# Moving the router and the first images' expert work into the last attention slots

**Profiler page.** How to read it: one execution, slowest core, us unless ns; L and a number is a source line. 1 busy time by engine, 2 the same in 40 slices (tenths; PEclk the granted TensorE clock), 3 DMA queues, 4 the chain that set the end, 5 groups by cost and what they waited for, 6 DMA issues and landing times.

```text
span 594.8 us, 13543 instructions
## 1 busy us (share of the span) xinstructions
PE 510.7 (86%) x4494; PEld 425.8 (72%) x4494; DVE 381.4 (64%) x667; ACT 339.0 (57%) x544; POOL 333.4 (56%) x463
## 2 busy tenths in 40 slices
PE   2993888999999999999999997883566789999996
PEld 2692677778777787777877776562466788888885
DVE  6485546667777878777887787563246545665653
ACT  1200233377676776667766774625726558788771
POOL 8020224277777877778777774524365464756760
PEclk9896989999999999999999998987779989999998
DMA  8400023378578676786766855604042334444421
GB/s 247 167 2 0 1 53 63 55 126 129 111 116 128 108 118 112 110 133 107 114 113 106 129 125 104 97 28 169 1 161 90 106 100 144 149 141 159 141 71 36
DMA packets 75347, 62.02 MB, mean 104 GB/s; under 512 B 7296, under 2 KB 70832, under 8 KB 75312
## 3 DMA queue, kind: packets, MB, share of 16 engines
q1 hardware_dynamic: 74464, 61.37, 48.1%
q10 hardware_dynamic: 848, 0.19, 0.2%
HBM read 23.52 MB, written 4.19 MB: 47 GB/s over the span
## 4 chain that ended last, share of the span: by engine, by line
PE 61%; ACT 15%; DVE 9%; issue 8%; POOL 3%; DVEq 2%; ACTq 1%; POOLq 0%
PE PO L1316 6%; PE PM L1201 4%; PE S L1293 4%; PE PM L1396 4%; PE S L1266 4%; PE PM L1203 4%; PE PM L1202 4%; ACT S L823 3%; PE S L1262 3%; PE PO L1228 2%; PE S L1277 2%; PE S L1247 2%; PE S L1282 2%; ACT hN L812 2%; PE S L1297 2%
## 5 line engine op out<-in xcount | busy, mean ns | idle before, releaser
L494 POOL TENSOR_SCALAR_AFFINE_SELECT PT<-PT 128x512 f32<-128x512 f32 x128 | 78.6, 638 | 69.1 <-ACT PT L766 69.1
L766 ACT ACTIVATE PT<-S 128x1536 f32<-128x1536 f32 x64 | 92.7, 1449 | 11.7 <-PE S L1297 10.9
L1064 DVE TENSOR_REDUCE mx<-S 128x4 f32<-128x1024 f32 x64 | 76.8, 1200 | 28.4 <-PE S L1266 28.4
L509 POOL TENSOR_TENSOR wL<-farena,wH 128x1024 fp32r<-128x1024 f32 x16 | 35.3, 2204 | 47.1 <-ACT wH L786 47.1
L1316 PE MATMUL PO<-PT,Va 128*32 128x256 f32 (+1 forms) x1024 | 55.8, 336 | 4.0 <-POOL PT L494 4.0
L452 POOL TENSOR_TENSOR QR<-QF,QB 128x512 f32<-128x512 f32 x32 | 37.1, 1158 | 38.9 <-ACT QB L723 38.6
L1040 DVE RECIPROCAL SC<-SC 128x256 f32<-128x256 f32 x32 | 55.6, 1738 | 0.9 <-DMA SC<-OS 0.8
L1128 DVE TENSOR_TENSOR gL<-S,gH 128x512 fp32r<-128x512 f32 x32 | 22.0, 691 | 52.0 <-ACT gH L827 52.0
L1293 PE MATMUL S<-QK 98*128 98x256 bf16 x256 | 39.6, 278 | 10.4 <-ACT PT L766 10.2
L823 ACT ACTIVATE S<-S,farena 128x256 f32<-128x256 f32 x64 | 25.8, 441 | 39.6 <-PE S L1203 39.6
L1067 DVE TENSOR_REDUCE mx<-S 128x4 f32<-128x512 f32 x64 | 43.5, 679 | 5.4 <-PE S L1282 5.4
(11 more groups left out here) (197 smaller groups left out, 1555.9 us busy)
## 6 DMA issues: line engine op xcount, KB each, us to landing
QK<-QB SPq DMA_DIRECT2D x192, 128.0 KB, 3.9
farena<-in_wx SPq DMA_DIRECT2D x16, 515.0 KB, 3.6
farena<-in_wx SPq DMA_DIRECT2D x16, 512.0 KB, 3.7
hN<-in_x SPq DMA_DIRECT2D x8, 512.0 KB, 9.5
AU<-OS SPq DMA_DIRECT2D x32, 128.0 KB, 3.9
SC<-OS SPq DMA_DIRECT2D x32, 128.0 KB, 3.6
out_h<-farena SPq DMA_DIRECT2D x16, 256.0 KB, 2.2
QK<-mB SPq DMA_DIRECT2D x64, 4.0 KB
```

Source lines behind the costliest of these rows:

```text
L494: pool.affine_select(out=v, in_=v, compare_op=ALU.is_ge, fill=0.0, base=0, pattern=[[0, GH], [1, P]], channel_multiplier=-1).then_inc(s_se ...
L766: nc.scalar.activation(PT[:, g, :], S2[:, :], ACT.Exp, scale=float(D) ** -0.5).then_inc(s_exp, 1)
L1064: dve.tensor_reduce(m[:, 1, :], S1[:, 0:1024].rearrange("p (h q) -> p h q", h=GH), AX, ALU.max).then_inc(s_mx, 1)
```

**Starting point.**

| | before |
|---|---|
| time, median of 3 | 596.28 us |
| the profiled execution | 596.58 us |
| its span | 594.8 us |
| PE busy | 510.7 us (86%) |
| DVE busy | 381.4 us (64%) |
| ACT busy | 339.0 us (57%) |
| POOL busy | 333.4 us (56%) |

**Reference program.**

```python
h = tok(x)                                   # 16 images, 256 x 256: Haar levels, reweighted, merged
h = h + attn(layernorm(h))                   # one causal attention per image, 16 heads of 16
h = h + ffn(layernorm(h))

def attn(x):                                 # per image
    q, k, v = heads(x @ W1 + b1)
    w = softmax(causal(q @ k.T / 4))
    return (w @ v) @ Wp + bp

def ffn(hs):                                 # per image
    last = hs[:, -1, :]                      # the last row alone chooses the expert
    sel = argmax(gelu(last @ Wp1 + bp1) @ Wp2 + bp2)
    g = gelu(hs @ W1[sel] + b1[sel])
    return hs + 0.3 * ((g @ W2[sel] + b2[sel]) @ Wo + bo)
```

**Modification.** The first router's steps move to slots 18 to 25 (the loop ends at slot 15). The memory is laid out anew: the GELU outputs, the down-projection's outputs and the final rows lie over the Q/K ring, the weights beside it. The loads of the first three experts are issued by halves behind slots 26 to 30. Statistics, normalised rows, transposes and weight splits of images 0 and 1 go into slots 26 to 31, the first up-projection into slots 30 and 31; one low part moves from GpSimd to VectorE. The preparation of the output bias moves from the router's first step to slot 30. The second router's steps are spread over images 2 to 5.

In the order of the diff, the functions named after and middle are those of GpSimd, of the queue that issues transfers, of ScalarE (middle stands ahead of a slot's second exponential), of VectorE and of TensorE.

```diff
+        gH, gL = late("gH", FT * S), late("gL", FT * S)
+        rH, rL = late("rH", CH * S), late("rL", CH * S)
+        fin = late("fin", TT * E, F32)
+        behind = late("behind", 512, F32)
         wH = late("wH", CH * FF + FT * E)
         wL = late("wL", CH * FF + FT * E)
-        gH, gL = late("gH", FT * S), late("gL", FT * S)
-        rH, rL = late("rH", CH * S), late("rL", CH * S)
...
-        LOOP0, LOOPS = 4, 5
+        LOOP0, LOOPS = 4, 3
         ROUTE0 = LOOP0 + 4 * LOOPS
+        ROUTER = {18: 0, 19: 1, 20: 2, 22: 3, 24: 4, 25: 5}
...
             for u in range(ROUTE0, UNITS - 1):
                 body(u, u // 2, u, 0)
-                router(0, u - ROUTE0)
+                if u in ROUTER:
+                    router(0, ROUTER[u])
+                after(u)
...
+            def after(u):
+                if u == 26:
+                    deviation(0, 0)
+                if u == 27:
+                    deviation(1, 1)
+                if u == 29:
+                    split_1(1, 1)
+                if u == 30:
+                    deviation(2, 0)
...
+            def after(u):
+                if u == 26:
+                    sp.wait_ge(f_idr, 16)
+                    load_1(0, 0, expert(0))
+                if u == 27:
+                    load_1(1, 1, expert(1))
+                    load_2(0, 0, expert(0))
+                if u == 28:
+                    load_2(1, 1, expert(1))
+                if u == 30:
+                    load_1(2, 0, expert(2))
...
+            def middle(u):
+                if u == 28:
+                    split_1(0, 0, 0)
+                if u == 29:
+                    ffn_base(0, 0)
+                    split_1(1, 1, 0)
+                if u == 30:
+                    ffn_base(1, 1)
+                    biases(0, 0, 0)
+                if u == 31:
+                    split_2(0, 0, 0)
+            def after(u):
+                if u == 27:
+                    ffn_xn(0, 0)
+                if u == 28:
+                    act.wait_ge(s_d, UNITS)
+                    act.wait_ge(s_v, B)
+                    ffn_xh(0, 0)
+                    ffn_xn(1, 1)
+                if u == 29:
+                    ffn_xh(1, 1)
...
+            def after(u):
+                if u == 26:
+                    ffn_in(0, 0)
+                if u == 27:
+                    ffn_in(1, 1)
+                if u == 28:
+                    dve.wait_ge(s_d, UNITS)
+                    dve.wait_ge(s_v, B)
+                    ffn_xt(0, 0)
+                    dve.wait_ge(f_h1, 1)
+                    tt_(wL[0][:, W1_], WX[0][:, W1_], wH[0][:, W1_], ALU.subtract).then_inc(f_l1, 1)
+                if u == 29:
+                    ffn_xt(1, 1)
+                if u == 30:
+                    ffn_in(2, 0)
+                    output_parts()
...
+                if isinstance(u, int) and u in (UNITS - 2, UNITS - 1):
+                    pe.wait_ge(s_mx, UNITS * 4)
+                    ffn_up(0, 0, 0, (0, 1) if u == UNITS - 2 else (2, 3))
                 if unit_ok(u):
                     scores_exp(u, k, 1)
-                if isinstance(u, int) and u == UNITS - 1:
-                    pe.wait_ge(s_mx, UNITS * 4)
-                    pe.wait_ge(s_ms, UNITS)
-                    ffn_up(0, 0, 0)
...
+            def after(u):
+                if u == 28:
+                    pe.wait_ge(s_qa, UNITS * 2)
+                    pe.wait_ge(s_va, B)
+                    pe.wait_ge(s_h2, 13)
+                    pe.wait_ge(f_lge, 1)
+                    ffn_tr(0, 0)
+                if u == 29:
+                    pe.wait_ge(s_h2, 14)
+                    ffn_tr(1, 1)
             slots(pe, slot, router, after)
+            last_slot(slot, UNITS - 1)
+            pe.wait_ge(s_exp, UNITS * 2)
+            ffn_up(1, 1, 0)
+            pe.wait_ge(s_h2, B - 1)
+            ffn_tr(2, 0)
+            pe.wait_ge(s_os, UNITS)
+            ffn_down(0, 0)
+            last_slot(slot, UNITS + 1)
             pe.wait_ge(s_ms, UNITS)
-            ffn_tr(0, 0)
-            last_slot(slot, UNITS - 1)
-            pe.wait_ge(s_h2, B - 1)
-            pe.wait_ge(s_os, UNITS)
-            pe.wait_ge(s_exp, UNITS * 2)
             pe.wait_ge(f_wo, 1)
-            ffn(0, 0, 0)
-            last_slot(slot, UNITS + 1)
+            ffn_y(0, 0)
+            ffn_down(1, 1)
+            ffn_up(2, 0, 1)
+            ffn_y(1, 1)
             pe.wait_ge(s_h2, B)
-            ffn(1, 1, 0)
-            for step, out_of_pm in ((2, f_lte), (3, f_gae)):
-                router(1, step)
-                pe.wait_ge(out_of_pm, 2)
-                ffn(step, step % 2, 1)
-            router(1, 4)
+            ffn(2, 0, 1)
+            ffn(3, 1, 1, (2, 3))
+            pe.wait_ge(f_gae, 2)
+            ffn(4, 0, 2, (4,))
             pe.wait_ge(f_lge, 2)
-            images(pe, ffn, B - 1, done=4)
+            ffn(5, 1, 2)
+            images(pe, ffn, B - 1, done=6)
```

More of the change, by code:

```diff
@@ L168, in tower @@
         W1_, W2_ = slice(0, CH * FF), slice(CH * FF, CH * FF + FT * E)
-        FARENA = ARENA - 2 * (2 * FT * S + 2 * CH * S) - 2 * CH * E
+        FARENA = ARENA - 2 * 2 * (CH * FF + FT * E) - 2 * CH * E
         farena = ctx.enter_context(nc.sbuf_tensor("farena", [P, FARENA], F32))
@@ L179, in tower @@
         WB = [carve(FT + CH) for _ in range(2)]
-        fin = [carve(TT * E) for _ in range(2)]
         wo_sb = carve(CH * E)
@@ L317, in tower, with slots @@
         FIRST, LAST = -3 * UPI, UNITS + 1
-        LOOP0, LOOPS = 4, 5
+        LOOP0, LOOPS = 4, 3
         ROUTE0 = LOOP0 + 4 * LOOPS
         NR = B // 2
-        def slots(eng, body, router):
+        ROUTER = {18: 0, 19: 1, 20: 2, 22: 3, 24: 4, 25: 5}
+        SETTLED = {2: 20, 3: 22, 4: 24}
+        def slots(eng, body, router, after):
             for u in range(0, LOOP0):
@@ L535, in ffn @@
                     split_1(n + 2, b)
[L537 to L540, removed]
+            def after(u):
[7 more added lines that the diff above has]
+                    deviation(2, 0)
+            slots(pool, slot, router, after)
             last_slot(slot, UNITS - 1)
+            split_2(0, 0)
             last_slot(slot, UNITS)
-            split_2(0, 0)
-            split_1(1, 1)
             normalise(UNITS + 1, B, UNITS + 1)
-            ffn(0, 0, 0)
-            deviation(3, 1)
+            split_2(1, 1)
+            split_1(2, 0)
+            ffn(1, 1, 0)
             router(1, 1)
-            pool.wait_ge(f_lrs, 2)
-            split_2(2, 0)
-            split_1(3, 1)
             for n in range(2, 4):
@@ L628, in router, with expert, load_1, load_2 @@
                     sp.dma_start(idxr[:, part_ * NR:(part_ + 1) * NR], idx8[:, part_, 0:1]).then_inc(f_idr, 16)
[L629 to L634, removed]
+                    if part_ == 1:
+                        sp.wait_ge(f_idr, 16 * 2)
+            def expert(n):
                 e = sp.value_load(idxr[0:1, bass.ds(n, 1)], min_val=0, max_val=NX - 1)
-                src = wx[bass.ds(e, 1)].rearrange("o p c -> (o p) c")
+                return wx[bass.ds(e, 1)].rearrange("o p c -> (o p) c")
+            def load_1(n, b, src):
                 need_sp(f_l1, n - 1)
                 sp.dma_start(WX[b][:, W1_], src[:, W1_]).then_inc(f_wx1[b], 16)
+            def load_2(n, b, src):
                 need_sp(f_l2, n - 1)
@@ L643, in load_expert @@
                 sp.dma_start(WX[b][:, CH * FF:WX_W], src[:, CH * FF:WX_W]).then_inc(f_wx2[b], 16)
+            def load_expert(n, b):
+                src = expert(n)
+                load_1(n, b, src)
+                load_2(n, b, src)
+            def after(u):
[9 more added lines that the diff above has]
+                    load_1(2, 0, expert(2))
             def store(n, b):
@@ L654, in ffn @@
                     load_expert(n + 3, 1 - b)
-            slots(sp, slot, router)
+            slots(sp, slot, router, after)
             for u in (UNITS - 1, UNITS):
                 last_slot(slot, u)
-            load_expert(2, 0)
+            load_2(2, 0, expert(2))
             ffn(0, 0, 0)
             router(1, 0)
-            for n in range(1, 4):
+            for n in range(1, 5):
                 ffn(n, n % 2, n // 2)
             router(1, 5)
-            ffn(4, 0, 2)
-            with sp.Fori(2, (B - 4) // 2) as it:
+            for n in range(5, 7):
+                ffn(n, n % 2, n // 2)
+            with sp.Fori(3, (B - 4) // 2) as it:
                 for i in (1, 2):
@@ L723, in slot @@
                     nc.scalar.copy(QB[:, odd, :, 0, :], QF[:, odd, :, :]).then_inc(s_hi, 1)
+                if isinstance(u, int):
+                    middle(u)
                 if unit_ok(u):
@@ L736, in slot @@
                 if isinstance(u, int) and u == UNITS - 1:
-                    act.wait_ge(s_p2, UNITS * 2)
-                    split_1(1, 1, 0)
-                    ffn_gelu(0, 0)
+                    ffn_gelu(0, 0, (0,))
                 if unit_ok(u):
@@ L766, in exponential @@
```

(122 more changed lines are left out.)

**After the run.** Faster: a run takes 5.5% less time than it did.

The changed kernel takes 563.02 us (median of four runs, 561.2 to 567.29) against 596.22 us before: a ratio of 0.9451, interval 0.939 to 0.9513, 33.2 us less. The forecast was 577 us with a range of 566 to 588, so the direction held, and the forecast gain of 19 us was not much more than half of the 33 us that came.

A forecast was written before the change was run, and what follows sets the result against it. TensorE was taken to bound the kernel nearly everywhere except where attention hands over to expert work. Three quarters of 22.3 us there, 17 us, plus 2 us for the second router gave 577 us, 8 in 10 between 566 and 588.

The forecast's parts named there:

- TensorE bounds the kernel, except at the seam, which is a chain of short steps: Where attention ends and expert work begins, 400 to 440 us, no engine is full and TensorE idles 19.65 us; elsewhere TensorE bounds.
- No matmul is removed; waiting and clock are won: From 400 to 440 us, the gain was to come from idle TensorE time and low clock, with every matmul kept.
- 22.3 us of idle time and low clock are to be won at the seam, a quarter of it is paid back, so 17: From 400 to 440 us: 17.4 us idle plus 4.9 us low clock, three quarters counted because the last units' chain stays.
- 2 us for the second router: In the expert stage, hanging the second router's steps behind longer TensorE work was to win 2 us.
- The first router comes earlier: In attention's slots, the router was to come six slots earlier; no separate size was given.
- Rival: slots 26 to 30 grow by some 5 us each: Moved pieces delay the last units' exponentials and maxima in in-order queues, giving about 610 us; slower had chance 0.08.

**Why the prediction was right in direction and too small.**

**The main cause of the outcome is the place of the first images' expert work.** With that work put back behind slot 30, the third expert's load and the order of the first three images with it, and the rest of the change kept, the kernel took 584.89 us and not 563.02: 21.9 us by the medians, 23.9 us by the traces from unit 18 on, of the 33. Where it stands ahead of the last unit, that unit's exponential waits for the second image's normalised rows, and TensorE is busy 4.68 and 2.76 us of two ten-microsecond windows at half clock; spread over slots 26 to 31, the last unit's output follows the one before after 8.00 us and not 24.04. (Times from unit to unit run, in one trace of each kernel, between the copies of their outputs out of PSUM, the memory that the matmuls write; those to an image run to the first instruction of its final rows. Unit 18 lies ahead of all moved work, unit 31 is attention's last.)

- *TensorE bounds the kernel, except at the seam, which is a chain of short steps.* Right about the seam, but it was not the only exception: before, TensorE was busy 6.53 us of 10 from 350 to 360 us, and 37.59 of the 47.99 us from image 0 to image 4. In the kernel before, moving only the second image's normalised rows behind the last unit's exponential brought that exponential 5.7 us closer (589.18 us), so it did stand in that chain.
- *No matmul is removed; waiting and clock are won.* Right. The same 4,494 matmuls were busy 510.7 us before and 500.4 after; the rest of the 35.7 us by which the trace became shorter (594.8 to 559.1) is less idle time.
- *22.3 us of idle time and low clock are to be won at the seam, a quarter of it is paid back, so 17.* This is the larger miss. The 22.3 us came near: unit 30 to 31 and unit 31 to image 0's rows took 21.5 us less with the moved work than without. The quarter was not paid. The argument was that the last units' own chain stays and that VectorE and ScalarE would have more to do inside it. With the moved work units 26 to 30 took 39.38 us, without it 38.23: 1.15 us were paid back. The rows fit this, without showing it to be the reason: from 380 to 400 us before, VectorE was busy 5.74 and 6.45 us and ScalarE 4.46 and 4.13 of each ten, and the up-projection fell into TensorE's own waits. The window was also cut too short at its end: besides the stretches up to image 0's rows, the placement brought another 3.6 us from image 0 to 4 (42.17 to 38.57 us).
- *2 us for the second router.* Mis-sized too, though by how much is open. Put back alone it lengthened the stretch from image 0 to image 4 by 7.1 us in the trace (45.67 and not 38.57), with three waits of TensorE on the router's results, 5.8 us together, where the changed kernel has one of 2.7, and a lower clock around them. The medians differ by 3.7 us (566.75 and 563.02), and the runs of the two overlap.
- *The first router comes earlier.* It was named and given no term. Done alone in the kernel before, it shortened the trace by 2.9 us from unit 18 on: 5.2 us of a stall at unit 25 to 26 were won, 3.85 us paid in the slots that carry it now, and the remaining 1.6 us came behind unit 26. The median fell by 5.5 us, to 590.27. The stall stood in the profile of before, outside the stretch that was read.
- *Rival: slots 26 to 30 grow by some 5 us each.* They did not: from unit 26 to unit 30 it took 39.57 us before, 39.38 after, and 38.23 with the moved work put back.

Put together from the traces, 23.9 us for the placement and 7.1 for the second router leave 2.0 of 33.0 for the rest, and the first router alone gave 2.9. By the medians the two are 21.9 and 3.7 of 33.2 us and leave 7.6, where the first router alone gave 5.5. The runs undo or do one part at a time, so that these add up is no proof that they don't act on each other. Of the placement's share, letting the first weights' low parts, and with them the third expert's load, come only where the old memory layout would have allowed them cost 6.8 us by the trace (570.11 us).

The lower clock is a part of both larger terms: on the same number of matmuls TensorE was busy 506.9 us with the first images' work put back and 503.3 us with the second router put back, and 500.4 in the changed kernel. From 410 to 420 us the granted clock was 0.50 before, where TensorE was busy 2.37 us of ten, and 1.00 after, where it was busy 9.75. The Trainium skill, "TensorE: Matmul & The Clock Gate", section "What's actually happening", says that the array runs at 1.2 GHz unless recent activity has released the gate. The traces agree.

**What to carry to other kernels.**

Where one stage hands over to the next, look for small preparations of the next stage that stand ahead of the last stage's work in an in-order queue, and spread them over the slots before, while engines off the critical path have room; then give the matmul engine a block of the next stage to fill the last units' waits. Price such a hand-over by everything idle around it and by the clock that returns with it, and, as far as this one case goes, take a discount for crowded queues only where a row shows a full engine. Give every part of a change its own term, the ones outside the stretch in view too.

**What the runs had not led one to expect.**

Kernels with the same code up to slot 27 reached unit 18 at different times: 288.01 us in the changed kernel and 290.55 us in the one that makes the first weights' low parts late. Two windows of the start, first of the changed kernel, then of the other:

```profile
20.00:40.00 20.00, 20.00 (x150) 17.75 (x149) 13.49 (x16) 3.51 (x6) 4.42 (x1) 1.00 0.09 28
```

```profile
20.00:40.00 20.00, 20.00 (x125) 16.03 (x124) 10.95 (x12) 3.50 (x6) 3.51 (x1) 0.91 0.09 28
```

TensorE is busy throughout in both, the granted clock is 1.00 in one and 0.91 in the other, and 150 against 125 matmuls start in it. The kernel before and the one with unit 31's exponential moved ahead, the same up to slot 30, differ more: unit 18 at 290.71 and 286.78 us, with a clock of 0.91 and 1.00 in that window. So an unedited start can move a whole run by 2.5 to 3.9 us, as much as a smaller effect here. Comparing traces from a landmark ahead of the edit takes it out, but then rests on one run of each kernel. For the second router it does not settle the size: the two traced runs reached unit 18 together (288.01 and 287.98 us), so their 7.1 us are no matter of the start, and whether late starts in other runs of the changed kernel, which took 561.2 to 567.29 us, bring the medians within 3.7 us is not shown. The profiled run of before had a late start as well: of its 35.7 us of difference 2.2 lie ahead of unit 15 (262.70 and 260.51 us), up to which both run the same code, 0.5 come from there to unit 18, where the changed kernel has left the loop, and 33.0 behind it.
